# Relative attention with the shift inside SBUF: three score buffers in turn, in-place sums, a new placing of the unshifted rows and of the output store

**Profile.** One profiled execution on the slowest core, in us unless ns is written; L12 is line 12 of the kernel. 1 busy time (PEld: TensorE's weight loads), 2 busy tenths in 40 slices (PEclk: granted clock), 3 DMA queues, 4 the chain that ended last, 5 costly groups with the idle time before them and its releaser, 6 DMA issues. The chain is left out here.

```text
span 3913.6 us, 79874 instructions
## 1 busy us (share of the span) xinstructions
PE 3155.4 (81%) x22900; PEld 2562.8 (65%) x22900; DVE 2744.7 (70%) x8031; ACT 2233.3 (57%) x3242; POOL 2093.0 (53%) x2926
## 2 busy tenths in 40 slices
PE   7986789858997347898888888888888888378994
PEld 6873378757886225676676677677767676367883
DVE  7878978867776644676666667676766676477774
ACT  3433234336775126777677677677767675156773
POOL 2222111167466217676676676767667674375664
PEclk9996689968999677999899899899989899678997
DMA  9102000012686767877787787777778685312776
GB/s 386 69 10 90 0 11 0 14 40 69 196 246 208 225 211 176 194 186 190 177 193 171 174 205 169 188 184 191 185 173 201 167 194 126 115 44 87 243 244 224
DMA packets 574862, 604.57 MB, mean 154 GB/s; under 512 B 379361, under 2 KB 422385, under 8 KB 571058
## 3 DMA queue, kind: packets, MB, share of 16 engines
q0 software_dynamic: 313088, 307.66, 31.1%
q1 hardware_dynamic: 261426, 292.45, 25.3%
HBM read 186.82 MB, written 124.78 MB: 80 GB/s over the span
## 5 line engine op out<-in xcount | busy, mean ns | idle before, releaser
L1962 POOL DMA_DIRECT2D rel_score<-rel_padded x2048 | 1257.7, 623 | 592.8 <-DVE rel_neg_max L2119 544.6
L2069 ACT ACTIVATE all_x<-all_x,rel_neg_max 128x512 f32<-128x512 f32 x1024 | 739.6, 724 | 222.4 <-DVE rel_neg_max L2119 187.8
L2119 DVE CUSTOM_DVE_ANT_0 all_x<-rel_s,rel_score 128x512 f32<-128x512 f32 x1024 | 691.3, 684 | 216.2 <-PE rel_s L1995 150.7
L2125 DVE COPY all_x<-rel_tps 128x512 f32<-128x512 f32 x896 | 617.3, 689 | 273.5 <-PE rel_tps L2004 269.7
L1995 PE MATMUL rel_s<-rel_keys,rel_s_queries 128*128 128x512 f32 x1024 | 591.2, 578 | 231.4 <-DVE rel_neg_max L2119 129.1
L2063 ACT COPY rel_padded<-rel_u 128x1024 f32<-128x1024 f32 x512 | 522.4, 1020 | 367.8 <-PE rel_u L1981 361.0
L2004 PE MATMUL rel_tps<-all_ident,all_x 128*128 128x128 f32 x4096 | 571.6, 286 | 19.5 <-issue 16.1
L1995 PEld LDWEIGHTS rel_s<-rel_keys,rel_s_queries 128*128 128x128 f32 x1024 | 325.3, 318 | 374.6 <-DVE rel_neg_max L2119 265.4
L2004 PEld LDWEIGHTS rel_tps<-all_ident,all_x 128*128 128x128 f32 x4096 | 513.8, 148 | 69.9 <-issue 31.3
L1981 PE MATMUL rel_u<-rel_pos,rel_u_queries 128*128 128x512 f32 x1024 | 475.4, 467 | 68.3 <-DMA rel_u_queries<-q_scratch 50.0
L1981 PEld LDWEIGHTS rel_u<-rel_pos,rel_u_queries 128*128 128x128 f32 x1024 | 339.3, 333 | 113.9 <-issue 55.9
(11 more groups left out here) (356 smaller groups left out, 5658.0 us busy)
## 6 DMA issues: line engine op xcount, KB each, us to landing
rel_score<-rel_padded POOLq DMA_DIRECT2D x2048, 128.0 KB, 5.1
moe1a_w<-w_rows_scratch SPq DMA_DIRECT2D x78, 512.0 KB
moe1b_w<-w_rows_scratch SPq DMA_DIRECT2D x78, 512.0 KB
expert_rows_scratch<-moe0a_zeros SPq DMA_DIRECT2D x24, 1397.5 KB, 36.2
rel_padded<-rel_padded SPq DMA_DIRECT2D x64, 224.0 KB, 6.0
q_scratch<-qkv_q_parts SPq DMA_DIRECT2D x48, 256.0 KB, 2.9
k_scratch<-qkv_k_parts SPq DMA_DIRECT2D x48, 256.0 KB, 3.5
rel_u_queries<-q_scratch SPq DMA_DIRECT2D x512, 24.0 KB
```

Source lines behind the costliest of these rows:

```text
L1962: pool.dma_start(run_of(g % 2, piece), shifted_run_of(g % 2, piece))\
L2069: act.activation(rows, rows, ACT.Exp, bias=neg_max[:, s % 4 * 2 + c:s % 4 * 2 + c + 1], scale=-1.0).then_inc(p_done, 1)
L2119: dve.tensor_tensor_reduce(probs[:, r, :], s_ps[c][:], score[g % 2][:, r, 0:S], 1.0, 3.0e38, ALU.add, ALU.min, accum_out=neg_max[:, s % 4 ...
L2125: dve.tensor_copy(probs[:, 2 * (s % UNIT) + c, :], t_ps[c][:]).then_inc(t_copied[c], 1)
```

**Starting point.**

| what | us |
|---|---|
| time, median of 3 | 3932.86 |
| lowest, highest | 3915.05, 3933.97 |
| profiled execution, own time | 3915.61 |
| its span | 3913.6 |
| first to last issue of GpSimd's shifted copies (start times) | 1472.8 to 3293.7 |
| first to last start of VectorE's sums | 1497.7 to 3319.1 |

**Reference program.**

```python
def _relative_shift(x):
    b, h, s, _ = x.shape
    x = jnp.pad(x, ((0, 0), (0, 0), (0, 0), (1, 0)))
    x = x.reshape(b, h, s + 1, s)
    return x[:, :, 1:, :].reshape(b, h, s, s)
...
content_score = jnp.einsum('bhsp,bhtp->bhst', q + u, k)
pos_score = jnp.einsum('bhsp,htp->bhst', q + v, pos)
pos_score = _relative_shift(pos_score)
score = (content_score + pos_score) / jnp.sqrt(jnp.float32(P))
weights = jax.nn.softmax(score, axis=-1)
out = jnp.einsum('bhst,bhtp->bhsp', weights, val)
```

**Patch.**

- Three score buffers are used in turn, one unit after the other; the third is the memory of `x`, widened by RUN elements to the padded row length. `Batch` carries the turn, and the loop over the sequences is unrolled by three, so that the buffer is known at build time.
- The sums are written over the shifted scores, and exponentials and transposed copies stay in the same buffer. There is no separate `probs`. VectorE's wait for the values of the unit before is gone; GpSimd's copies wait for the values of the unit three before to be weighed, and no longer for the sums of the unit two before.
- The eight rounds of unshifted rows of a unit go to steps 0 to 5 (`AHEAD`: one, two, one, one, one, two); steps 6 and 7 have none.
- ScalarE's copies of transposes are those of steps 4 and 5 of a unit, where they were those of steps 3 and 7.
- SyncE stores the outputs of a sequence at the end of its work for the next sequence's first unit, where it was in the middle of that for the second.

```diff
-    ACT_COPIES = (3,)
+    ACT_COPIES = (4, 5)
+    TURNS = 3
+    AHEAD = [(0,), (1, 2), (3,), (4,), (5,), (6, 7), (), ()]
...
+        def buffer(self, g):
+            return (self.turn * HEAD_GROUPS + g) % TURNS
...
+    def over_turns(eng, body):
+
+        body(batch(0))
+        with eng.Fori(0, (B - 1) // TURNS - 1) as i:
+            for k in range(TURNS):
+                body(Batch(i * TURNS + (1 + k), (1 + k) % TURNS))
+        for n in range(B - TURNS, B):
+            body(batch(n))
...
-        score = [ph.sb(f"score{i}", [P, RUN, PAD_W]) for i in range(2)]
-        probs = x[:].rearrange("p (r e) -> p r e", r=RUN)
+        score = [ph.sb(f"score{i}", [P, RUN, PAD_W]) for i in range(TURNS - 1)]
+        score.append(x[:].rearrange("p (r e) -> p r e", r=RUN))
...
-            if not (isinstance(b, int) and b * HEAD_GROUPS + g < 2):
-                wait_apart(eng, max_done, RUN * (b * HEAD_GROUPS + g - 1), passed)
+            if not (b.known() and b.unit(g) < TURNS):
+                wait_apart(eng, pv_ready, TILES * (b.unit(g) - TURNS + 1), passed)
...
-                    if g == 1 and has_previous(b):
-                        store_outputs(b - 1)
                     if unit_after(b, g, 1):
                         wait_apart(sp, s_ready, RUN * N + RUN // 2, passed)
                         load_queries(s_queries, s_queries_loaded, *unit_after(b, g, 1), 0)
                     if unit_after(b, g, 3):
                         wait_apart(sp, u_ready, UNIT * (N + 2) + UNIT // 2, passed)
                         load_queries(u_queries, u_queries_loaded, *unit_after(b, g, 3), 0)
+                    if g == 0 and has_previous(b.n):
+                        store_outputs(b.moved(-1))
...
                     for c in range(2):
                         if now:
                             content(b, s, c)
-                        if ahead:
-                            unshifted(*ahead, s % UNIT, c)
+                        for z in rounds[:1]:
+                            unshifted(*ahead, z, c)
                     if lag(b, s, T_LAG):
                         transpose(*lag(b, s, T_LAG))
+                    for z in rounds[1:]:
+                        unshifted(*ahead, z, 0)
+                        unshifted(*ahead, z, 1)
...
-                    if r % 4 == 0 and not (isinstance(b, int) and N == 0):
-                        dve.wait_ge(pv_ready, TILES * (N - 1) + r // 4 + 1)
-                    dve.tensor_tensor_reduce(probs[:, r, :], s_ps[c][:], score[g % 2][:, r, 0:S], 1.0, 3.0e38, ALU.add,
+                    dve.tensor_tensor_reduce(rows, s_ps[c][:], rows, 1.0, 3.0e38, ALU.add,
                                              ALU.min, accum_out=neg_max[:, s % 4 * 2 + c:s % 4 * 2 + c + 1])\
                         .then_inc(max_done, 1)
...
-        x = ph.sb("x", [P, B * S])
+        x = ph.sb("x", [P, B * S + RUN])
```

More of the change, by code:

```diff
@@ L8 @@
 from contextlib import ExitStack
+from dataclasses import dataclass
 import numpy as np
@@ L1756, in relative_attention_phase, with moved, unit, known @@
     QUERY_LOADS = KEY_LOADS = 16 * GROUP
+    @dataclass(frozen=True)
+    class Batch:
+        n: object
+        turn: int
+        def moved(self, by):
+            return Batch(self.n + by, (self.turn + by) % TURNS)
+        def unit(self, g):
+            return self.n * HEAD_GROUPS + g
+        def buffer(self, g):
+            return (self.turn * HEAD_GROUPS + g) % TURNS
+        def known(self):
+            return isinstance(self.n, int)
+    def batch(n):
+        return Batch(n, n % TURNS)
+    def over_turns(eng, body):
[5 more added lines that the diff above has]
+            body(batch(n))
     def lag(b, s, by):
         if s >= by:
-            return None if isinstance(b, int) and b == B else (b, s - by)
-        return (b - 1, s - by + STEPS) if has_previous(b) else None
+            return None if b.known() and b.n == B else (b, s - by)
+        return (b.moved(-1), s - by + STEPS) if has_previous(b.n) else None
     def unit_after(b, g, by):
@@ L1767, in unit_after, with body @@
             return b, g + by
-        return (b + 1, g + by - HEAD_GROUPS) if has_next(b) else None
+        return (b.moved(1), g + by - HEAD_GROUPS) if has_next(b.n) else None
     def over_steps(eng, step):
-        for s in range(STEPS):
-            step(0, s)
-        with eng.Fori(1, B - 1) as b:
+        def body(b):
             for s in range(STEPS):
                 step(b, s)
-        for s in range(STEPS):
-            step(B - 1, s)
+        over_turns(eng, body)
         for s in range(OUT_LAG):
-            step(B, s)
+            step(batch(B), s)
     with Phase(nc, "rel") as ph:
@@ L1847, in wait_for_run @@
         def wait_for_run(eng, b, g):
-            wait_apart(eng, u_copied, UNIT * (b * HEAD_GROUPS + g) + UNIT, passed)
+            wait_apart(eng, u_copied, UNIT * b.unit(g) + UNIT, passed)
             wait_apart(eng, wrap_moved[g % 2], 16 * uses(b, g) + 16, passed)
-            if not (isinstance(b, int) and b * HEAD_GROUPS + g < 2):
-                wait_apart(eng, max_done, RUN * (b * HEAD_GROUPS + g - 1), passed)
+            if not (b.known() and b.unit(g) < TURNS):
+                wait_apart(eng, pv_ready, TILES * (b.unit(g) - TURNS + 1), passed)
         def diagonal(queries, h):
@@ L1869, in load_keys @@
                         sp.dma_start(keys[g % 2][h * SLOT:h * SLOT + PARTS, :].bitcast(F32),
-                                     head_keys(scratch["k"], b, g * GROUP + h)).then_inc(keys_loaded[g % 2], 16)
+                                     head_keys(scratch["k"], b.n, g * GROUP + h)).then_inc(keys_loaded[g % 2], 16)
                 def load_values(b, g):
-                    sp.dma_start(values[g % 2][:].rearrange("p t h c -> p (t h c)"), group_values(scratch, b, g))\
+                    sp.dma_start(values[g % 2][:].rearrange("p t h c -> p (t h c)"), group_values(scratch, b.n, g))\
                         .then_inc(values_loaded[g % 2], 16)
                 def move_behind(b, g):
-                    wait_apart(sp, u_copied, UNIT * (b * HEAD_GROUPS + g) + 1, passed)
+                    wait_apart(sp, u_copied, UNIT * b.unit(g) + 1, passed)
                     for first, n in ((0, P - 16), (P - 16, 15)):
@@ L1887, in store_outputs @@
                 def store_outputs(b):
-                    wait_apart(sp, o_done, HEAD_GROUPS * b + HEAD_GROUPS, passed)
-                    sp.dma_start(x_by_rows(scratch["o"], b, 1).rearrange("p b e -> p (b e)"),
+                    wait_apart(sp, o_done, b.unit(HEAD_GROUPS), passed)
+                    sp.dma_start(x_by_rows(scratch["o"], b.n, 1).rearrange("p b e -> p (b e)"),
                                  out_rows[:].rearrange("p t h c -> p (t h c)")).then_inc(o_stored, 16)
@@ L1893, in _ @@
                 sp.wait_ge(operands_set, 1)
-                load_queries(u_queries, u_queries_loaded, 0, 0, 0)
-                load_queries(u_queries, u_queries_loaded, 0, 0, 1)
-                load_queries(s_queries, s_queries_loaded, 0, 0, 0)
+                load_queries(u_queries, u_queries_loaded, batch(0), 0, 0)
+                load_queries(u_queries, u_queries_loaded, batch(0), 0, 1)
+                load_queries(s_queries, s_queries_loaded, batch(0), 0, 0)
                 sp.wait_ge(padded_set, 1)
[L1898 to L1901, removed]
+                move_behind(batch(0), 0)
+                load_keys(batch(0), 0)
+                load_values(batch(0), 0)
+                move_wrapped(batch(0), 0)
                 wait_apart(sp, u_ready, UNIT // 2, passed)
-                load_queries(u_queries, u_queries_loaded, 0, 1, 0)
+                load_queries(u_queries, u_queries_loaded, batch(0), 1, 0)
                 wait_apart(sp, u_ready, UNIT, passed)
-                load_queries(u_queries, u_queries_loaded, 0, 1, 1)
-                move_behind(0, 1)
+                load_queries(u_queries, u_queries_loaded, batch(0), 1, 1)
+                move_behind(batch(0), 1)
                 wait_apart(sp, u_ready, UNIT + UNIT // 2, passed)
-                load_queries(u_queries, u_queries_loaded, 0, 2, 0)
-                move_wrapped(0, 1)
+                load_queries(u_queries, u_queries_loaded, batch(0), 2, 0)
+                move_wrapped(batch(0), 1)
                 def unit(b, g):
-                    N = b * HEAD_GROUPS + g
-                    first = isinstance(b, int) and N == 0
+                    N = b.unit(g)
+                    first = b.known() and N == 0
                     if unit_after(b, g, 2):
@@ L1937, in unit, with units @@
                         load_queries(u_queries, u_queries_loaded, *unit_after(b, g, 3), 0)
-                for g in range(HEAD_GROUPS):
-                    unit(0, g)
-                with sp.Fori(1, B - 1) as b:
+                    if g == 0 and has_previous(b.n):
+                        store_outputs(b.moved(-1))
+                def units(b):
                     for g in range(HEAD_GROUPS):
```

(68 more changed lines are left out.)

6 lines of the change are left out of this document (3 added, 3 removed).

**Forecast.** No engine was taken as full in the attention phase; DMA work of 22 us per unit ruled out under 23 us. Store 92 us plus third buffer 64 us gave 156 us off 3932.86: 3777 us, range 3640 to 3880.

**Effect.** Run time went down by 2.9%.

| kernel | median us | lowest to highest us |
|---|---|---|
| before | 3930.03 | 3915.05 to 3933.97 |
| after | 3810.02 | 3803.83 to 3824.76 |

The ratio is 0.9707, 95% interval 0.9666 to 0.9748: 120 us or 2.9% faster. 156 us were forecast.

A forecast was written before the change was run, and what follows sets the result against it.

The forecast's parts named there:

- The store's term: Attention phase, VectorE's wait for the output store: its unit falls from 35.5 to about 29.4 us, 92 us in 15 sequences.
- the third buffer's term: Attention phase: with a third buffer and earlier rows, VectorE's wait for GpSimd's copies goes, 1 us per unit, 64 us.
- The wait that was to stay: At a unit's start TensorE waited 2.67 us, read as for query loads, whose issue the change leaves where it is.
- The feared slowdown: Copies across each unit's start compete with query loads: each boundary 3 us longer, 192 us, about 3969 us; slower 0.06.

**Why the prediction was right in direction and about 30% too large.**

**Main cause.** The kernel became faster because VectorE no longer waits for the store of the previous sequence's outputs. Before, this wait was 122.5 us in 15 waits, always in the second unit of a sequence. With nothing but the store moved to the end of SyncE's work for the first unit, the kernel took 3820.1 us against 3910.1 us, 90 us less; the whole change gave 120 us (3930.0 to 3810.0 us), where 156 us were forecast.

**The store's term was right in size, if the store is moved alone.** The prediction priced the store at 92 us, by the difference between a unit with the wait (35.5 us) and one without (29.4 us), in 15 sequences. Measured alone, it is 90 us. Pricing the stall by whole units was better than by the wait's own total: the 122.5 us were not gained in full, since TensorE's waits for query loads rose from 61 to 128 us in the phase when the store moved.

**The step that missed is the third buffer's term.** It gave 1 us to each of 64 units, 64 us, for GpSimd's shifted copies no longer coming too late. On top of the early store, all the rest of the change gave far less: three buffers, sums in place and the loop over three sequences, with the unshifted rows one round per step, took the kernel from 3820.1 to 3798.7 us, 21 us. And GpSimd's copies are not what it removed. The prediction rested on one wait of 3.67 us in a timeline; in the kernel before, VectorE waits for these copies 6 times, 17.2 us in all, in 1800 us. GpSimd's long idle times (544.6 us behind VectorE's sums) cost little, as its copies were nearly always in time all the same. Nor did the copies move ahead by the two steps in which the rows are ready sooner: in the median they begin 2.5 us before the first sum of the unit ahead of theirs, and 0.8 us before. In the kernel after, GpSimd waits for the values of an earlier unit to be weighed (231 us) and for SyncE's row moves (134 us).

**The wait that was to stay was misread.** The prediction took TensorE's 2.67 us before the first matmul of a unit as a wait for query loads, which the change would leave as they are. The last query load that this matmul needs had landed 4.8 us before it. The wait stands at the turn of the loop over the sequences: 13 such waits, 34 us, at the 13 turns in the kernel before, and 13 again, 48.8 us, with three of four query loads left out and only the store moved. In the changed kernel the loop takes three sequences in a turn, and 3 such waits are left, 8.6 us. What TensorE does in them the profile does not show. The last step of a unit and the first of the next took 11.8 us together at a turn and 6.4 us between the first and second unit of a sequence, so ten turns fewer are worth 50 to 60 us, an estimate from these means. The prediction had no term for the turns.

**Why the gains did not add up.** The prediction added its two terms. With the store put back late and the rest of the change kept, the kernel took 3858.6 us against 3910.1 us: the rest is worth 51.5 us without the early store and 18 to 21 us with it, and the store 90 us alone and about 60 us with the rest. That 51.5 us come near the 64 us of the third buffer's term is luck: the copies' waits were 17.2 us in all, and what fits in size is the turns of the loop. No kernel had the longer loop alone, so this stays argued. The stall for the store let SyncE catch up: the unit behind it took 25.0 us in the mean, and 27.1 us once the stall was gone, and the waits for query loads were 24 us with the late store and 66 us with the early one. Each part removes waits ahead of the same late queue, which then takes back a share.

**The placing of the rows had no term, and had no effect on the time.** With the rows put back to one round per step and all else of the change kept, the ratio is 0.9704 against 0.9707. The double rounds make TensorE wait 105 us in the phase for ScalarE's copies, as two rounds in succession share one PSUM tile, and the steps without rows give it back: the mean unit is 27.0 us with the double rounds and 26.9 us with one row a step.

**The waits for query loads stayed.** They are 61 us in the phase before and 66 us after. With three of four query loads left out, the changed kernel fell from 0.9707 to 0.9526 of before, the sums of the phase from 1724.5 to 1644.9 us, and SyncE waited 701 us of 1500 for TensorE where it had waited 53. Fewer bytes alone do not help: cutting each load to one of 24 partitions, with as many loads, made an issue take 584 ns for 304 and the kernel slower, 3972 us. Together the two runs point to SyncE's queue, to the time and order of its work, as the limit. SyncE issues 16 query loads and some others in a unit, in program order, and 194 us of 1500 us it stands at the semaphore of its own move of the row behind each run, with the queries of the next unit behind it. By the Trainium skill, "DMA: Bandwidth & Descriptors", section "Anatomy of one DMA — SWDGE (gpsimd) path", DMA engines do not wait on semaphores; the wait is done by the issuing sequencer before the DMA is dispatched. The trace agrees: the 194.4 us in 56 waits are SyncE's own.

**The feared slowdown did not come.** It was that GpSimd's copies, now running across each unit's start, delay the query loads by 3 us a unit. TensorE's waits for queries are 66 us in the whole change, where the kernel before has 61 us and the early store alone 128 us. Copies and query loads do meet, though, before as after: in the changed kernel, from 1600 to 3100 us, SyncE took 0.87 us in the mean to issue a query load while GpSimd was issuing its copies, and 0.41 us at other times; in the kernel before it is 0.78 and 0.43 us.

**What stays open.** With a quarter of the query loads, the two-buffer kernel with the early store is faster than the three-buffer one, 3707 against 3734 us, although it has ten turns of the loop more. The double rounds are the likely cause: the third step takes 3.62 us in the median with one round per step, and with the double rounds 4.86 us, or 6.4 us at a clock of 0.73 in 24 of 61 units. But three buffers with even rows and few loads were not tried, so it is argued and not shown.

**The clock.** A stall can cost more than its length. In the changed kernel the first step of a unit in which TensorE waited 4.62 us for a query load took 9.43 us at a granted clock of 0.64, and the same step of the next unit 3.71 us at 1.00: 5.7 us for a wait of 4.6 us. By the Trainium skill, "TensorE: Matmul & The Clock Gate", section "HAM oscillation — how this bites in real kernels", a wait for DMA in each tile sends the clock back to 1.2 GHz each time, and the way up to 2.4 GHz is then paid again in every tile; the trace agrees for this wait. It also has a fall without one: behind a wait of 1.26 us for ScalarE's copy, the third step ran at 0.73 in 18 of 61 units of the changed kernel, 6.4 us for 4.86, and at 1.00 in the others with the same wait.

**What to carry to other kernels.**

Before pricing a wait from one spot of a timeline, take its total and its count over the stage, and look at where it recurs. The 3.67 us that were to be gained in every unit were the longest of 6 waits, 17.2 us in all; the total is the first estimate of what a spare buffer can give, to which only the lower clock behind the waits can add. The 2.67 us that looked like late data came once at each turn of a loop, whatever was loaded. When a stall is removed, look at the queues that were early only because of it: here SyncE's waits for TensorE fell from 173 to 53 us, the sign that it is the next limit, and gains measured one by one no longer add. In a queue that works in order, a wait for the queue's own transfer holds back every load behind it, so the number of DMAs and the order of waits count there, also where bytes do not.

**What the runs showed of the hardware.**

A load of one partition took longer to issue from SyncE than the same load of 24 partitions, 584 ns for 304 in the median and 572 for 298 at the least, with 1.0 KB for 24.0 KB. I had expected a smaller load to be no dearer.

At a turn of the loop over the sequences TensorE stood idle for 2.3 to 2.9 us in the kernel before, 2.6 to 3.2 us in the changed one and 2.8 to 4.9 us in the two-buffer kernel with a quarter of the query loads, with nothing in the profile that it waited for. Around the turn VectorE's sums lost 5 to 8 us against other borders of two units.
